# Group-by-group convolution with a raw fp32 first group, bias seeded in PSUM, and four split-row tiles

## The diff under test

- Chunks are in order of groups: all four image quads of group 0, then of group 1, and so on. A pair of tiles still needs four chunks, and inputs and outputs are laid out to match on the host. Each filter is thus needed only once its group begins, and the loads are put in that order.
- The four chunks of group 0 are convolved as plain fp32, two matmuls on unsplit `x_raw` and `toep_raw`.
- ScalarE writes the bias into the PSUM bank before a chunk's sums (`seed`), and the matmuls add onto it. Chunk 0 has its bias added by VectorE in the bank. `y_b` is gone: VectorE transposes from PSUM.
- Four convolution banks in place of three, six `x_raw` buffers in place of four (freed by the convolution, as `x_lo` shares their room), and four tiles of `a_hi`/`a_lo` in place of three.
- `t2` is gone: T2 overwrites block B22, which is loaded a second time later into the room of B12.
- The warm-up is 8 fp32r matmuls of 512 columns in place of 14 fp32 ones of 128 columns. TensorE's order in the convolution stage, and the orders of ScalarE and VectorE, are new.

The core of the diff:

```diff
-X_RAW = 4
+X_RAW = 6
 X_SLOTS = 3
-X_AHEAD = X_SLOTS
-Y_SLOTS = 4
-Y_TILES = 3
-CONV_BANKS = 3
-
-CONV_BANK = tuple(c % CONV_BANKS for c in range(CHUNKS - 1)) + (1,)
+Y_TILES = 4
+CONV_BANKS = 4
+
+CONV_BANK = (0, 1, 2, 3, 0, 1, 2, 3, 0, 1, 2, 0, 1, 2, 0, 1)
+
+
+RAW_CHUNKS = GROUPS
 SIDE_PIECES = 2
 SIDE_STEPS = KSTEPS // SIDE_PIECES
-BIASED_BY_VECTOR = (1, 3, 5)
-WARM_UP = 14
+WARM_UP = 8
...
-A_FIRST_SLOT = 4
+
+A_SLOT_ORDER = (2, 3, 0, 1, 6, 7, 4, 5)
...
-        conv_banks = (ps_x[:, 2, :], ps_x[:, 3, :], ps_y[:, 3, :])
-
-        def wait_biased(eng, chunk):
-            by_vector = sum(c <= chunk for c in BIASED_BY_VECTOR)
-            if chunk in BIASED_BY_VECTOR:
-                eng.wait_ge(biased_by_vector, by_vector)
-            else:
-                eng.wait_ge(biased_by_scalar, chunk + 1 - by_vector)
+        conv_banks = (ps_x[:, 3, :], ps_x[:, 2, :], ps_y[:, 3, :], ps_x[:, 1, :])
...
+        def images(chunk):
+            at = chunk % GROUPS * QUAD
+            return bias[:, chunk // GROUPS, at:at + QUAD]
...
-            if m == M_T2:
-                return t2[:, step, :]
-            block = {M_B11: B11, M_B21: B21, M_T3: B11, M_T1: B12, M_B22: B22, M_T4: B21}[m]
+
+            block = {M_B11: B11, M_B21: B21, M_T2: B22, M_T3: B11, M_T1: B12, M_B22: B12, M_T4: B21}[m]
...
             def load_x(chunk):
                 if chunk >= X_RAW:
-                    sp.wait_ge(x_lo_ready, chunk - X_RAW + 1)
+                    sp.wait_ge(conv_done, chunk - X_RAW + 1)
...
-            for g in range(GROUPS):
-                load_x(g)
-                load_toep(g)
+            load_x(0)
+            load_toep(0)
+            load_x(1)
+            load_x(2)
+            load_x(3)
+            load_toep(1)
+            load_x(4)
+            load_x(5)
             load_side(0)
-            load_x(4)
             load_side(1)
-            load_x(5)
+            load_x(6)
+            load_x(7)
             load_w(B11)
-            load_x(6)
             load_w(B21)
-            load_x(7)
+            load_toep(2)
+            load_x(8)
+            load_x(9)
             for quad in range(QUADS):
                 load_res("00", res00, quad)
-            load_x(8)
+            load_x(10)
+            load_x(11)
+            load_toep(3)
             load_w(B12)
-            load_x(9)
-            load_x(10)
+            load_x(12)
+            load_x(13)
             load_w(B22)
-            for chunk in range(11, CHUNKS):
-                load_x(chunk)
+            load_x(14)
+            load_x(15)
+            for quad in range(QUADS):
+                load_res("01", res01, quad)
...
+            sp.wait_ge(b_lo_ready, (M_T1 + 1) * HSTEPS)
+            sp.dma_start(flat(w_raw[:, B12, :, :]), w_main[B22]).then_inc(b22_again, 16)
...
+            def convolve_raw(chunk):
+                pe.wait_ge(x_in[chunk], 16)
+                pe.wait_ge(toep_in[0], 16)
+                if chunk >= 1:
+                    pe.wait_ge(seeded, chunk)
+                for h in range(2):
+                    last = nc.tensor.matmul(conv_bank(chunk), toep_raw[:, 0, h * P:(h + 1) * P],
+                                            blocks(x_raw, chunk, h), start=(chunk == 0 and h == 0), stop=(h == 1),
+                                            skip_group_check=True)
+                last.then_inc(conv_done, 1)
+
             def convolve(chunk):
-                group, slot = chunk % GROUPS, chunk % X_SLOTS
-                if chunk < GROUPS:
-                    pe.wait_ge(toep_hi_ready, group + 1)
-                pe.wait_ge(x_hi_ready, chunk + 1)
-                if chunk >= CONV_BANKS:
-
-                    wait_biased(pe, max(c for c in range(chunk) if CONV_BANK[c] == CONV_BANK[chunk]))
-                pairs = (toep_hi, x_hi), (toep_lo, x_hi), (toep_hi, x_lo)
-                products = [(w, v, h) for w, v in pairs for h in range(2)]
+                group = chunk // GROUPS
+                pe.wait_ge(toep_hi_ready, group)
+                pe.wait_ge(x_hi_ready, chunk - RAW_CHUNKS + 1)
+                pe.wait_ge(seeded, chunk)
+                products = [(w, v, h) for w, v in ((toep_hi, x_hi), (toep_hi, x_lo), (toep_lo, x_hi)) for h in range(2)]
                 for i, (w, v, h) in enumerate(products):
-                    if w is toep_lo and h == 0 and chunk < GROUPS:
-                        pe.wait_ge(toep_lo_ready, group + 1)
                     if v is x_lo and h == 0:
-                        pe.wait_ge(x_lo_ready, chunk + 1)
-                    blocks = v[:, slot, :].rearrange("p (n b) -> p n b", n=QUAD)[:, :, h:h + BLOCKS]
-                    last = nc.tensor.matmul(conv_banks[CONV_BANK[chunk]], w[:, group, h * P:(h + 1) * P], blocks,
-                                            start=(i == 0), stop=(i == len(products) - 1))
+                        pe.wait_ge(x_lo_ready, chunk - RAW_CHUNKS + 1)
+                    if w is toep_lo and h == 0:
+                        pe.wait_ge(toep_lo_ready, group)
+                    slot = chunk % (X_RAW if v is x_lo else X_SLOTS)
+                    last = nc.tensor.matmul(conv_bank(chunk), w[:, group, h * P:(h + 1) * P], blocks(v, slot, h),
+                                            start=False, stop=(i == len(products) - 1), skip_group_check=True)
                 last.then_inc(conv_done, 1)
 
...
+            for i in range(WARM_UP):
+                last = nc.tensor.matmul(conv_banks[i % CONV_BANKS], ones[:, :],
+                                        ones[:, :].unsqueeze(1).to_broadcast([P, QUAD, P]), start=True, stop=True)
+            last.then_inc(warmed, 1)
+
             make_bias()
-            for chunk in range(1, 6):
-                convolve(chunk)
+            for chunk in range(RAW_CHUNKS):
+                convolve_raw(chunk)
+            convolve(4)
+            convolve(5)
+            side(0)
+            convolve(6)
+            convolve(7)
+            side(1)
             pe.wait_ge(consts_ready, 2)
-            for quad in range(QUADS):
-                side(2 * quad)
+            for quad in range(QUADS - 1):
                 product1(quad)
-                if quad < QUADS - 1:
-                    convolve(6 + GROUPS * quad)
                 product2(quad)
-                if quad < QUADS - 1:
-                    convolve(7 + GROUPS * quad)
-                side(2 * quad + 1)
-                for chunk in range(8 + GROUPS * quad, min(10 + GROUPS * quad, CHUNKS)):
-                    convolve(chunk)
+                for i in range(PAIR):
+                    if quad < PAIR:
+                        convolve(8 + GROUPS * quad + 2 * i)
+                        convolve(9 + GROUPS * quad + 2 * i)
+                    side(2 * quad + 2 + i)
+            product1(QUADS - 1)
+            product2(QUADS - 1)
...
+            def seed(chunk):
+
+                if chunk == 1:
+                    act.wait_ge(warmed, 1)
+                    act.wait_ge(bias_ready, 1)
+                if before_in_bank(chunk) is not None:
+                    act.wait_ge(y_transposed, before_in_bank(chunk) + 1)
+                nc.scalar.activation(conv_bank(chunk).rearrange("p (n b) -> p n b", n=QUAD),
+                                     images(chunk).unsqueeze(2).to_broadcast([P, QUAD, BLOCKS]), ACT.Copy
+                                     ).then_inc(seeded, 1)
...
             def add_bias(chunk):
+
                 dve.wait_ge(bias_ready, 1)
                 dve.wait_ge(conv_done, chunk + 1)
-                if chunk >= Y_SLOTS:
-                    dve.wait_ge(y_transposed, chunk - Y_SLOTS + 1)
-                quad = chunk // GROUPS
-                nc.vector.tensor_tensor(
-                    y_b[:, chunk % Y_SLOTS, :].rearrange("p (a n b) -> p a n b", a=B_HI, n=QUAD),
-                    conv_banks[CONV_BANK[chunk]].rearrange("p (n a b) -> p a n b", a=B_HI, n=QUAD),
-                    bias[:, chunk % GROUPS, quad * QUAD:(quad + 1) * QUAD].unsqueeze(1).unsqueeze(3)
-                    .to_broadcast([P, B_HI, QUAD, SQ]), ALU.add).then_inc(biased_by_vector, 1)
+                bank = conv_bank(chunk).rearrange("p (n b) -> p n b", n=QUAD)
+                nc.vector.tensor_tensor(bank, bank, images(chunk).unsqueeze(2).to_broadcast([P, QUAD, BLOCKS]), ALU.add
+                                        ).then_inc(biased, 1)
 
             def transpose_y(chunk):
-                wait_biased(dve, chunk)
+                if chunk == 0:
+                    dve.wait_ge(biased, 1)
+                else:
+                    dve.wait_ge(conv_done, chunk + 1)
                 nc.vector.transpose(
                     y_of(y_raw[:, chunk // PAIR, :, :], chunk).rearrange("p (t b) (n o) -> p b n t o", t=T_LO, n=QUAD),
-                    y_b[:, chunk % Y_SLOTS, :].rearrange("p (b n t o) -> p b n t o", b=B_HI, n=QUAD, t=T_LO)
+                    conv_bank(chunk).rearrange("p (n b t o) -> p b n t o", n=QUAD, b=B_HI, t=T_LO)
                 ).then_inc(y_transposed, 1)
```

(213 more changed lines are left out.)

94 lines of the change are left out of this document (15 added, 79 removed).

## The computation

```python
y = conv1d(x, L0_cond_weight, pad=4, groups=4) + (cond_128 @ L0_cond_c_weight.T)[:, :, None] + fside_S_0[None, :, None]
yf = y.reshape(128 * 64, 1024)
base = yf @ base_W.T
top_vals, top_idx = top_k(yf @ gate_W.T, 2)              # 28 experts
gate = scatter(softmax(top_vals), top_idx)
h = einsum('nd,erd->ner', yf, lora_A) * (gate * 2.0)[:, :, None]   # rank 8
out = x + (base + einsum('ner,eor->no', h, lora_B)).reshape(x.shape)
```

## Baseline

| what | value |
|---|---|
| measured times | 192.14, 176.55, 192.25 us (median 192.14) |
| profiled execution, its own time | 174.74 us |
| its span on the slowest core (core 1) | 173.2 us; the cores 171.4 to 173.2 |
| granted TensorE clock, mean of each core | 0.96 to 0.989 |
| busy: TensorE / weight loads / VectorE / ScalarE | 92% / 77% / 69% / 40% |
| largest shares of the chain that ended last | TensorE 79%, DMA 10%, ScalarE 3% |
| HBM read / written by one core | 15.13 MB / 4.19 MB |

### Its profile

One profiled execution on the slowest core, in us unless ns is written; L12 is line 12 of the kernel. 1 busy time (PEld: TensorE's weight loads), 2 busy tenths in 40 slices (PEclk: granted clock), 3 DMA queues, 4 the chain that ended last, 5 costly groups with the idle time before them and its releaser, 6 DMA issues.

```text
span 173.2 us, 2785 instructions; the slowest of 8 cores (171.4 to 173.2 us)
## 1 busy us (share of the span) xinstructions
PE 159.6 (92%) x790; PEld 133.1 (77%) x790; DVE 119.9 (69%) x230; ACT 69.8 (40%) x158; POOL 0.9 (1%) x8
## 2 busy tenths in 40 slices
PE   6984685939999999999999999999999999999993
PEld 6962373717998899889898888888888888888893
DVE  0356998763469699999999899998739782221121
ACT  3439655660582559045466444953011351000000
POOL 2000000000000000000000000000000000000000
PEclk9999999685999999999999999999999999999999
DMA  4999999961022000007815200004730411111111
GB/s 113 181 303 335 309 295 348 312 202 45 0 65 61 0 0 2 6 0 218 223 47 144 70 0 0 4 2 130 234 123 11 176 62 71 74 73 75 68 65 61
DMA packets 8927, 19.51 MB, mean 113 GB/s; under 512 B 1248, under 2 KB 2016, under 8 KB 8288
## 3 DMA queue, kind: packets, MB, share of 16 engines
q1 hardware_dynamic: 8624, 19.29, 36.1%
q10 hardware_dynamic: 288, 0.04, 0.2%
HBM read 15.13 MB, written 4.19 MB: 112 GB/s over the span
## 4 chain that ended last, share of the span: by engine, by line
PE 79%; DMA 10%; ACT 3%; issue 3%; DVE 2%; SPq 2%; DVEq 0%; ACTq 0%
PE ps_x L431 23%; PE ps_y L431 19%; PE ps_y L419 11%; PE ps_x L401 7%; PE ps_y L439 7%; PE ps_x L439 6%; DMA x_raw<-x_conv 5%; DMA toep_raw<-toep 5%; PE ps_y L401 2%; ACT y_b L586 2%; PE ps_y L510 1%; SPq L294 1%; PE ps_y L497 1%; PE ps_x L497 1%; DVE b_lo L774 1%
## 5 line engine op out<-in xcount | busy, mean ns | idle before, releaser
L431 PE MATMUL ps_x<-b_lo,a_hi 128*128 128x512 f32 x60 | 23.8, 397 | 1.1 <-DVE b_lo L774 1.1
L431 PE MATMUL ps_x<-b_hi,a_hi 128*128 128x512 f32 x60 | 23.7, 395 | 0.7 <-ACT b_hi L629 0.7
L431 PE MATMUL ps_x<-b_hi,a_lo 128*128 128x512 f32 x60 | 23.7, 395 | 0.0
L836 DVE TENSOR_TENSOR res<-ps_x,res 128x512 f32<-128x512 f32 x19 | 13.1, 690 | 13.6 <-PE ps_x L439 9.9
L431 PE MATMUL ps_y<-b_hi,a_hi 128*128 128x512 f32 x48 | 19.4, 403 | 1.8 <-ACT b_hi L629 1.8
L752 DVE STREAM_TRANSPOSE y_raw<-y_b 128x512 f32<-128x512 f32 x16 | 11.3, 709 | 13.0 <-ACT y_b L586 12.7
L576 ACT ACTIVATE x_hi<-x_raw 128x516 fp32r<-128x516 f32 x16 | 10.2, 638 | 25.0 <-PE ps_x L401 13.7
L431 PE MATMUL ps_y<-b_lo,a_hi 128*128 128x512 f32 x48 | 19.4, 404 | 0.9 <-DVE b_lo L774 0.9
L645 ACT ACTIVATE a_hi<-y_raw 128x512 fp32r<-128x512 f32 x20 | 11.8, 626 | 20.1 <-PE ps_y L431 15.9
L431 PE MATMUL ps_y<-b_hi,a_lo 128*128 128x512 f32 x48 | 19.2, 400 | 0.0
L836 DVE TENSOR_TENSOR res<-ps_y,res 128x512 f32<-128x512 f32 x16 | 11.0, 688 | 10.7 <-PE ps_y L439 9.7
(11 more groups left out here) (101 smaller groups left out, 281.6 us busy)
## 6 DMA issues: line engine op xcount, KB each, us to landing
x_raw<-x_conv SPq DMA_DIRECT2D x16, 258.0 KB, 7.2
w_raw<-w_main SPq DMA_DIRECT2D x4, 1024.0 KB, 12.3
res<-x_rows SPq DMA_DIRECT2D x16, 256.0 KB, 5.3
out_rows<-res SPq DMA_DIRECT2D x15, 256.0 KB, 2.0
ws_raw<-w_side SPq DMA_DIRECT2D x2, 504.0 KB, 8.4
lw_raw<-w_lora SPq DMA_DIRECT2D x1, 896.0 KB, 6.0
toep_raw<-toep SPq DMA_DIRECT2D x4, 128.0 KB, 6.0
out_rows<-res SPq DMA_DIRECT2D x2, 128.0 KB, 1.7
```

Source lines behind the costliest of these rows:

```text
L431: last = nc.tensor.matmul(bank, a[:, slot, step, :], b[:, matrix % 2, step, :], start=(start and step == 0 and i == 0), stop=(stop and ste ...
L836: nc.vector.tensor_tensor(res[:, quad, :], bank, res[:, quad, :], ALU.add).then_inc(done, 1)
```

## Timing with the edit

The edit saved 5.5% of the run time.

The kernel after takes 165.97 us (165.93 to 166.01 in three of its four runs) against 174.8 to 176.55 us before: a ratio of 0.9448, with a 95% interval of 0.9336 to 0.9559, 5.5% faster. The medians over all runs, 165.99 and 184.34 us, are not the pair to compare, as they hold runs in which the cores of one half of the chip ran slower than the others. 167.5 us was predicted.

A forecast was written before the change was run, and what follows sets the result against it. TensorE was taken to bound the kernel, with gains only in the first 50 us: 174.7 - 6.5 (idle) - 3.6 (low clock) + 2.9 (raw chunks) = 167.5 us, 160 to 175 us eight times in ten.

The forecast's parts named there:

- The gain can only come from the first 50 us, where TensorE idles 9.5 us and loses 5.1 us to a low clock: TensorE runs gapless at full clock from 50 us on; before, 6.75 and 2.75 us idle, 3.1 and 2.0 us low clock.
- 3 us of idle time stay, 6.5 us are won: TensorE's standstill between 10 and 40 us: 3 us kept, 6.5 us won, as VectorE becomes the nearest limit.
- 1.5 us of low clock stay, 3.6 us are won: Granted clock of 0.69 and then 0.80 in the first 50 us: 1.5 us of its cost kept, 3.6 us won.
- The raw chunks cost 2.9 us: Four fp32 chunks on TensorE: at most 2.9 us each against 1.43 us; half the difference taken, 2.9 us more for four.
- The bias leaves the path between convolution and transpose: Hop from PSUM over ScalarE's bias (1.14 us) to the transpose goes; counted within the 6.5 us of idle time won.
- VectorE becomes the nearest limit: VectorE, in its fixed order, limits next, so 3 us of idle time and 1.5 us of low clock are kept.
- The second load of B22 and the removed bias passes are off the path: The extra B22 load and the dropped bias passes were held to be off the path, with no term in the sum.

## Review

### Why the prediction was right, and where its steps missed

The main cause: TensorE hardly stands still any more, and no longer runs at the lower clock, while the first weights and filters arrive. From 10 to 50 us it stood still 9.5 us in the old kernel and 2.0 us in the new one, and the granted clock there, 0.69 from 30 to 40 us and 0.80 from 40 to 50 us, is now 1.00. The convolution stage ends 9.3 us earlier (product6, the first product behind it, starts at 81.88 us against 91.20 us) and everything behind it takes as long as before (82.5 against 82.0 us). Some 3.7 us of the gain is the granted clock: dummy matmuls in the gaps of the old kernel, and nothing else, took it from 175.21 to 171.49 us. The rest is mainly idle time. No single part of the change did it. Undone alone in the new kernel: the bias added by ScalarE behind the sums cost 7.2 us (173.19 us), four x buffers and three banks 5.6 us (171.58), the old load order 5.0 us (170.96) and the first base product ahead of the last two of the eight convolutions and the second side product 3.4 us (169.35), against 165.97 us. These sum to over twice the gain. Each of the four runs had gaps of TensorE back and a granted clock below 1.00 on its slowest core, so the parts look like links of one chain and not like terms of a sum; no run undid two of them together.

Point by point:

- *The gain can only come from the first 50 us, where TensorE idles 9.5 us and loses 5.1 us to a low clock.* Right. The stage is all that changed.
- *3 us of idle time stay, 6.5 us are won.* In the same stretch, 10 to 50 us, 2.0 us stayed, so 7.5 us were won. But a wait of 1.5 us came later, at 65 us, which was not in the sum, so 6.0 us are left. The 2.0 us that stayed are mostly one wait of 1.47 us for ScalarE's split of the weights of product2, and ScalarE was late as it had stood 1.51 us for an x load.
- *1.5 us of low clock stay, 3.6 us are won.* That some would stay is wrong: none stayed on the slowest core behind 10 us, so by the rows all 5.1 us went, 1.5 us more than forecast. The 5.1 us count all time at the lower clock as lost, also where TensorE waited in it (from 38 to 40 us the clock was 0.50, with a wait of 0.93 us inside). The filler matmuls put the time behind it at 3.7 us, close to the 3.6 us that were forecast, but as the price of all of it and not of a part.
- *The raw chunks cost 2.9 us.* The number came out, 8.5 us for four against 5.7 us for four in fp32r, so 2.8 us, but by luck. At the full pace a raw chunk took 1.72 us against 1.43 us, which makes 1.2 us for four. The other 1.6 us came as the first two ran mostly at half pace (5.05 us for the two), on a slow start that seven of the eight cores had and that the prediction did not foresee: it halved its price because the warm-up that it was read from had run cold. The same step counted on the unsplit group as a help, and that failed: with the group split again the kernel took 164.16 us, not more. What ScalarE and VectorE save there was not what TensorE waited for.
- *The bias leaves the path between convolution and transpose.* Right, and understated: it was named beside the loads with 1.14 us, and to lose it was dearest: 7.2 us, or 5.4 us between cores that started at the same pace. Part of that is ScalarE, then busy 18.87 of the 20 us from 10 to 30 us and in another order. The change takes a hop out of every chunk, halves ScalarE's work on it (seeds follow each other 0.52 us apart, a pass behind the sums took 1.14 us), and lets a bank be prepared before it is needed.
- *VectorE becomes the nearest limit.* Right: 17.84 of 20 us busy from 10 to 30 us, and the new wait at 65 us is for its transpose, behind the gate arithmetic in its fixed order.
- *The second load of B22 and the removed bias passes are off the path.* The first is right: no wait of TensorE names that load. The second failed: with the passes put back the kernel took 173.19 us, and in the old kernel TensorE had stood 2.2 us for one of them on ScalarE and 1.0 us for one on VectorE.

The sum came out at 167.5 us against 165.97, 1.5 us too high. Where the 1.5 us lie stays open: if the clock gave the 5.1 us of the rows, that term alone explains them; if it gave the 3.7 us of the filler run, it does not. One thing was not in the sum at all: with its shorter warm-up TensorE starts its first real matmuls at 5.81 us instead of 6.98 us, and then runs them at half pace on most cores. The group order of the chunks, the fourth tile of split rows and the new warm-up were not tried alone.

The Trainium skill, in "TensorE: Matmul & The Clock Gate", section "HAM oscillation — how this bites in real kernels", tells of kernels in which waits for loads let the array's clock fall again and again, so that the cost is paid beyond the wait; the trace agrees, with a clock of 0.69 from 30 to 40 us in the gaps of the kernel before and 1.00 once they are filled. The waits here were short, 2.2 us at the longest, and most of them were for splits and bias passes rather than for the loads themselves.

The Trainium skill, in "PSUM — Partial Sum Buffer", section "The four PSUM rules", states that a matmul without the start flag adds onto what ScalarE wrote only where the written mark is set, as it is once a matmul has written there. It would explain that the new warm-up writes the four convolution banks; no run here varied that. That chunk 0 is not seeded has a plainer reason in the trace: its matmuls start at 7.51 us, and ScalarE's first seed, which waits for the bias, starts at 8.17 us.

### What to carry to other kernels

Here the loads kept the queue full and TensorE still had gaps, and the cure was not fewer bytes but the order. So in such a kernel put the work whose inputs are small and early (here eight convolutions and two side products) ahead of the first work that needs the large ones, and give the small inputs the room to arrive first. Price a gap on TensorE by its length and the clock behind it; dummy matmuls in the gaps of the old kernel are a cheap way to learn the second part. Undo parts one by one before believing in any of them: here one of the five that were undone, the raw fp32 group, gave nothing (164.16 us without it against 165.97 us).

### What the runs showed of the hardware

- Matmuls that do nothing made a kernel faster: 36 of them, 175.21 to 171.49 us, with the mean granted clock of a core going from 0.95 to 0.99 up to 0.998 to 1.000.
- The granted clock reads 1.00 in the rows from the first us on, while the matmuls tell otherwise. The weight loads between the raw matmuls of the kernel after took 0.34 us each until 10.2 us and 0.19 us from 10.8 us on, as the matmuls went from 0.85 us apart to 0.43 us. TensorE had run its warm-up from 1.4 to 5.2 us, then waited 0.66 us for the conditioning weights and then ran eight matmul records of 16 columns. The wait is not what decides: cores 2 and 3 started without it and were slow too. On core 7 of the same run, where no such slow loads stand behind 4.1 us, two raw chunks took 3.52 us (6.34 to 9.86) against 5.04 us on core 0.

Timeline of the weight loads of core 0 (start us, us, engine line op):

```profile
10.21 0.34 PEld L411 LDWEIGHTS ps_x<-x_raw,toep_raw 128*128 128x128 f32 x1 [0.52 <-issue]
10.84 0.19 PEld L411 LDWEIGHTS ps_x<-x_raw,toep_raw 128*128 128x128 f32 x1 [0.29 <-issue]
```

- Behind the same wait the pace fell on one core and not on another. In the run with the bias added behind the sums, cores 0 and 5 both waited 1.8 us for a split of the side weights; behind it eight matmuls of 252 columns took 1.09 us on core 0 and 1.91 us on core 5. Why was not tried.
- An fp32 matmul of 512 columns takes 0.86 us at the full clock (1.72 us for the two of a chunk), 3.6 times the 0.24 us of an fp32r one (1.43 us for six). With six fp32r matmuls for two of fp32 the raw way costs TensorE 0.29 us more a chunk, at the full clock.
- VectorE transposes from PSUM as fast as from SBUF: 709 ns for 128 x 512 in both kernels.
